# Q and K groups moved between the layer-norm tiles, V as one block behind them, and the sums of w1 beside V

**Profile.** One profiled execution on the slowest core, in us unless ns is written; L12 is line 12 of the kernel. 1 busy time (PEld: TensorE's weight loads), 2 busy tenths in 40 slices (PEclk: granted clock), 3 DMA queues, 4 the chain that ended last, 5 costly groups with the idle time before them and its releaser, 6 DMA issues.

```text
span 1088.1 us, 21110 instructions; the slowest of 8 cores (1073.1 to 1088.1 us)
## 1 busy us (share of the span) xinstructions
PE 943.8 (87%) x6612; PEld 584.6 (54%) x6612; DVE 700.5 (64%) x1173; ACT 520.4 (48%) x1011; POOL 136.0 (12%) x154
## 2 busy tenths in 40 slices
PE   0498969999998777761979999999999999999996
PEld 0243435555555233331768668587684866848632
DVE  2593578888884577765589874654747537475463
ACT  1116237887888356654546427064270642706300
POOL 2230100000000455553000000000000000000000
PEclk9998989999998888885889999999999999999999
DMA  9749599999971345563563501020110201002021
GB/s 184 146 145 283 117 278 239 263 262 256 265 223 47 153 133 185 156 177 125 198 210 110 182 27 53 20 79 20 40 40 20 79 20 54 27 1 79 1 71 46
DMA packets 74669, 136.34 MB, mean 125 GB/s; under 512 B 38338, under 2 KB 42690, under 8 KB 74564
## 3 DMA queue, kind: packets, MB, share of 16 engines
q1 hardware_dynamic: 55668, 126.52, 37.0%
q0 software_dynamic: 18896, 8.49, 6.7%
HBM read 118.31 MB, written 25.17 MB: 132 GB/s over the span
## 4 chain that ended last, share of the span: by engine, by line
PE 46%; DVE 4%; issue 2%; ACT 0%; DVEq 0%; POOL 0%; POOLq 0%; ACTq 0%
PE pA L988 20%; PE pM L1026 18%; PE pC L1004 7%; DVE apar L1190 2%; PE pC L1015 0%; DVE B2all L1172 0%; DVE st L1119 0%; DVE Hi L1217 0%; ACT Hs L1076 0%; DVE x4b L1138 0%; DVE x2re L1132 0%; DVE t16f L1166 0%; PE pC L1010 0%; DVE apar L1182 0%; DVE H2q L1157 0%
## 5 line engine op out<-in xcount | busy, mean ns | idle before, releaser
L988 PE MATMUL pA<-x3w,w1r 128*128 128x258 bf16 x2048 | 274.7, 277 | 4.9 <-POOL x3w L1093 4.7
L1026 PE MATMUL pM<-B2all,H2q 128*128 128x512 fp8e4 x1024 | 226.4, 381 | 2.4 <-DVE x4b L1138 2.4
L1065 ACT CAST Ab<-pA 128x258 bf16<-128x258 f32 x256 | 96.3, 376 | 266.9 <-PE pA L988 263.8
L988 PEld LDWEIGHTS pA<-x3w,w1r 128*128 128x128 fp8e4 x2048 | 200.4, 98 | 38.2 <-issue 5.9
L1190 DVE TENSOR_REDUCE apar<-Hs 128x256 f32<-128x2048 f32 (+2 forms) x40 | 116.5, 2912 | 120.3 <-ACT Hs L1076 118.9
L1026 PEld LDWEIGHTS pM<-B2all,H2q 128*128 128x128 bf16 x1024 | 100.4, 98 | 121.3 <-issue 5.4
L1076 ACT ACTIVATE Hs<-pC,cbs,mwc 128x256 f32<-128x256 f32 x256 | 145.1, 567 | 1.5 <-issue 0.7
L421 ACT ACTIVATE Ex<-pS,negC 128x384 bf16<-128x384 f32 (+1 forms) x256 | 129.5, 567 | 33.8 <-PE pS L319 33.5
L1004 PE MATMUL pC<-Ab,diag 128*128 128x256 bf16 x768 | 125.8, 273 | 0.5 <-ACT Hs L1076 0.5
L765 PE MATMUL po<-wvs,aT 128*128 128x512 bf16 x256 | 74.4, 443 | 10.1 <-ACT aT L782 9.9
L1004 PEld LDWEIGHTS pC<-Ab,diag 128*128 128x128 bf16 x768 | 74.6, 97 | 12.1 <-issue 0.8
(11 more groups left out here) (131 smaller groups left out, 1107.3 us busy)
## 6 DMA issues: line engine op xcount, KB each, us to landing
wst<-w1t SPq DMA_DIRECT2D x64, 512.0 KB, 6.6
wst<-w2t SPq DMA_DIRECT2D x32, 512.0 KB, 6.0
xin<-x SPq DMA_DIRECT2D x16, 512.0 KB, 4.6
xre<-x SPq DMA_DIRECT2D x16, 512.0 KB, 5.6
x2sp<-x2f SPq DMA_DIRECT2D x16, 512.0 KB, 6.1
x2re<-w2t SPq DMA_DIRECT2D x16, 512.0 KB, 4.5
x4b<-w2t SPq DMA_DIRECT2D x16, 512.0 KB, 5.7
x2re<-x2sp SPq DMA_DIRECT2D x16, 512.0 KB, 4.7
```

Source lines behind the costliest of these rows:

```text
L988: ins = e.matmul(pA[n % 2][:, 0:258], w1r[:, d * DH + h * 128:d * DH + (h + 1) * 128], x3w[s % 2][:, d * 260 + 1:d * 260 + 259], start=(d ...
L1026: ins = e.matmul(pM[i * 2 + ofs][:, :], H2q[sm % 2][:, h * TS + i * 128:h * TS + (i + 1) * 128], w2r[:, h * D + ofs * 512:h * D + (ofs + 1 ...
L1065: e.copy(Ab[n % 4][:, :], pA[n % 2][:, 0:258]).then_inc(s_aev, 1)
```

**Starting point.**

- time, median of 3 runs: 1089.11 us (1088.64 to 1092.53)
- the profiled execution: 1089.72 us, span 1088.1 us on the slowest core
- spans of the 8 cores: 1073.1 to 1088.1 us
- TensorE busy: 943.8 us, 87% of the span
- VectorE, ScalarE, GpSimd busy: 700.5, 520.4 and 136.0 us
- written by DMA: 136.34 MB

**Computes.**

```python
h = heads-attention over layernorm(x):  q, k, v = ln(x) @ wq + bq, ln(x) @ wk + bk, ln(x) @ wv + bv
    # 16 heads of 64; each block of 128 queries sees its own and the two neighbouring blocks of keys,
    # masked to |distance| <= 128; softmax; out @ wo + bo
x = x + layernorm(h)
f = bit_linear(silu(conv1d(bit_linear(layernorm(x), w1))), w2)
    # bit_linear: activations rounded to 8 bits by row, weights to -1, 0, 1 by the mean of |w|
x = x + layernorm(f)
```

**Change tried.** The first 12 Q and K groups are made between the tiles: after every fourth tile's transposes come the three groups (Q of pair 0, K of pair 0, Q of pair 1) on those 512 rows. V follows as one block of 32 groups, with the guard sum before its last two tiles. The x loads no longer wait for wv and have four buffers; the first slices of wq and wk are issued at the start, and wv at tiles 6 and 9. All 32 sums of |w1| go beside the V block, 24 on ScalarE and 8 on VectorE; the sign pass starts at unit 4 of the loop instead of unit 12. The loads of wo and of later slices of wq and wk stand where they stood in the program: behind the last V group. Hunks that only rename buffers or semaphores are left out.

```diff
-    VLAG = 5
-    SA = 12
+    SA = 24
+
+    PRO = [q + ofs for q in range(4) for ofs in (0, 4, 8)]
+
+    def qk_pos(G):
+        return PRO.index(G) if G < len(PRO) else G
...
-    xin = [sb(st1, f"xin_{i}", [128, D], F32) for i in range(3)]
+    xin = [sb(st1, f"xin_{i}", [128, D], F32) for i in range(4)]
...
     def piece_used(e, k):
-        if k < SA:
-            e.wait_ge(s_wsA, k + 1)
+        if k >= 32:
+            e.wait_ge(s_wdv, k - SA + 1)
+        elif k % 4 == 3:
+            e.wait_ge(s_wdv, k // 4 + 1)
         else:
-            e.wait_ge(s_wdv, k - SA + 1)
+            e.wait_ge(s_wsA, k - k // 4 + 1)
...
-    MEAN1, MEAN2 = 12, 122
-    for G in range(LEAD // 2):
-        if G == 10:
-            slots.append(("guard", 0))
+    MEAN1, MEAN2 = 4, 104
+    for G in PRO:
         slots.append(("qk", G))
+    slots.append(("guard", 0))
...
         @blk.sync
...
             x_load(2)
-            e.dma_start(out=bvB[:, :], in_=dbv[0:1, :].partition_broadcast(128)).then_inc(s_bv, 16)
+            x_load(3)
...
-            for t in range(3, NT):
-                if t == 4:
-                    e.wait_ge(s_wv, 32)
+            for t in range(4, NT):
                 x_load(t)
-            for k in range(SA):
+            e.dma_start(out=bvB[:, :], in_=dbv[0:1, :].partition_broadcast(128)).then_inc(s_bv, 16)
+            for k in range(32 + 4):
                 w_load(k)
...
         @blk.tensor
...
             def v_rows(t):
                 e.wait_ge(s_tev, 2 * t + 2)
                 for ofs in range(2):
                     g = 2 * t + ofs
-                    if g >= 4:
+                    if g < 2:
+                        e.wait_ge(s_qe, 11 + g)
+                    elif g == 28:
+                        e.wait_ge(s_gr, 1)
+                    elif g >= 4:
                         e.wait_ge(s_vev, g - 3)
...
             def qk_half(G, half):
...
-                    if i == 0:
-                        e.wait_ge(s_wqk[p % 2], 32 * (p // 2 + 1))
+                    if G == 0:
+                        e.wait_ge(s_wq0, 16)
+                    elif G == 4:
+                        e.wait_ge(s_wk0, 16)
+                    elif G == 8:
+                        e.wait_ge(s_wq1, 16)
+                    elif G == 12:
+                        e.wait_ge(s_wk1, 16)
+                    elif i == 0:
+                        e.wait_ge(s_wqk[p % 2], 32 * (p // 2))
...
             e.wait_ge(s_iden, 1)
-            for t in range(NT + VLAG):
-                if t < NT:
-                    x_transposes(t)
-                if t == VLAG:
-                    e.wait_ge(s_wv, 32)
-                if t >= VLAG:
-                    v_rows(t - VLAG)
             e.wait_ge(s_ones, 1)
-            for G in range(LEAD // 2):
-                if G == 10:
+            for t in range(NT):
+                x_transposes(t)
+                if t % 4 == 3:
+                    e.wait_ge(s_tev, 2 * t + 2)
+                    for G in PRO[3 * (t // 4):3 * (t // 4) + 3]:
+                        qk_half(G, 0)
+                        qk_half(G, 1)
+            e.wait_ge(s_wv, 32)
+            for t in range(NT):
+                if t == 14:
                     guard_sum(0)
-                qk_half(G, 0)
-                qk_half(G, 1)
+                v_rows(t)
...
         @blk.scalar
...
             for t in range(NT):
                 x_evac(t)
-                if t >= 10:
-                    for k in (2 * t - 20, 2 * t - 19):
-                        e.wait_ge(s_wld[k % 4], 16 * (k // 4 + 1))
-                        if k >= 1:
-                            e.wait_ge(s_wsA, k)
-                        e.activation(out=wjk[:, :], in_=wst[k % 4][:, :], func=AF.Abs,
-                                     accum_out=wsum[:, k:k + 1]).then_inc(s_wsA, 1)
-            e.wait_ge(s_small, 80)
-            for G in range(LEAD // 2):
-                qk_evac(G)
+                if t == 3:
+                    e.wait_ge(s_small, 80)
+                if t % 4 == 3:
+                    for G in PRO[3 * (t // 4):3 * (t // 4) + 3]:
+                        qk_evac(G)
+            for k in range(32):
+                if k % 4 < 3:
+                    e.wait_ge(s_wld[k % 4], 16 * (k // 4 + 1))
+                    if k >= 1:
+                        e.wait_ge(s_wsA, k - k // 4)
+                    e.activation(out=wjk[:, :], in_=wst[k % 4][:, :], func=AF.Abs,
+                                 accum_out=wsum[:, k:k + 1]).then_inc(s_wsA, 1)
...
         @blk.gpsimd
...
                     if p >= 2:
-                        e.wait_ge(s_qk, 8 * (p - 2) + 8)
+                        e.wait_ge(s_qk, 12 if p == 2 else 8 * (p - 2) + 8)
...
-            for i in range(2):
+            def wqk_first(name, dst, p, signal):
+                e.dma_start(out=dst[p].ap().rearrange("p (i c) -> p i c", i=NC),
+                            in_=dw[name].rearrange("(i p) c -> p i c", p=128)[:, :, p * 128:(p + 1) * 128]
+                            ).then_inc(signal, 16)
+
+            def wv_load(i):
                 e.dma_start(out=wvs.ap().rearrange("p (i c) -> p i c", i=NC)[:, 4 * i:4 * i + 4, :],
                             in_=dw["wv"].rearrange("(i p) c -> p i c", p=128)[:, 4 * i:4 * i + 4, :]
                             ).then_inc(s_wv, 16)
+
+            wqk_first("wq", wqs, 0, s_wq0)
             e.wait_ge(s_ones, 1)
             rstd(0)
+            wqk_first("wk", wks, 0, s_wk0)
             rstd(1)
+            wqk_first("wq", wqs, 1, s_wq1)
             e.dma_start(out=mask01[:], in_=dmask[:, :]).then_inc(s_mask, 16)
             for t in range(2, NT):
                 rstd(t)
-                if t == 2:
-                    wqk_load(0)
-                if t == 4:
-                    wqk_load(1)
+                if t == 6:
+                    wv_load(0)
+                if t == 9:
+                    wv_load(1)
+                if t == 12:
+                    wqk_first("wk", wks, 1, s_wk1)
...
         @blk.vector
...
             def weights():
-                for k in range(SA, 32):
-                    e.wait_ge(s_wld[k % 4], 16 * (k // 4 + 1))
-                    e.reduce_sum(wsum[:, k:k + 1], wst[k % 4][:, :], axis=AXX,
-                                 apply_absolute_value=True).then_inc(s_wdv, 1)
-                    yield
-                for _ in range(LEAD // 2 + MEAN1 - (32 - SA)):
-                    yield
                 for i in range(32):
...
-                if t == VLAG + 2:
-                    e.wait_ge(s_bv, 16)
-                if t >= VLAG + 2:
-                    v_evac(t - VLAG - 2)
-            for t in range(NT - VLAG - 1, NT):
-                v_evac(t)
...
+            for t in range(NT):
+                if t < len(PRO):
+                    qk_max(PRO[t])
+                v_evac(t)
+                if t == 13:
+                    guard_col(0)
+                if t % 2 == 0:
+                    k = 2 * t + 3
+                    e.wait_ge(s_wld[3], 16 * (k // 4 + 1))
+                    e.reduce_sum(wsum[:, k:k + 1], wst[3][:, :], axis=AXX,
+                                 apply_absolute_value=True).then_inc(s_wdv, 1)
             work = weights()
-            for G in range(LEAD // 2):
-                qk_max(G)
-                if G == 9:
-                    next(work, None)
-                    guard_col(0)
-                else:
-                    next(work, None)
...
-                    next(work, None)
+                    if u >= MEAN1:
+                        next(work, None)
```

More of the change, by code:

```diff
@@ L137, in build_nc @@
         "s_idf", "s_bv", "s_small", "s_iden", "s_mask", "s_ones", "s_vones"))
-    s_xin = sems("s_xin", 3)
+    s_xin = sems("s_xin", 4)
     s_l1v, s_l1r, s_l1a, s_l1t, s_tev, s_wv, s_vmm, s_vev = (sem(n) for n in (
@@ L141, in build_nc @@
     s_wqk = sems("s_wqk", 2)
+    s_wq0, s_wk0, s_wq1, s_wk1 = sem("s_wq0"), sem("s_wk0"), sem("s_wq1"), sem("s_wk1")
     s_qk, s_qe, s_mv, s_gmm, s_gr, s_ng, s_ec = (sem(n) for n in (
@@ L187, in slot_free @@
         if r < 2:
-            e.wait_ge(s_vev, 29 + r)
+            return
+        if r in (13, 14):
+            e.wait_ge(s_vev, 43 - r)
             return
@@ L191, in slot_free @@
         if kind == "qk":
-            e.wait_ge(s_qe, i + 1)
+            e.wait_ge(s_qe, qk_pos(i) + 1)
         elif kind == "guard":
@@ L209, in x_load @@
             def x_load(t):
[L210 to L213, removed]
+                if t >= 4:
+                    e.wait_ge(s_l1a, t - 3)
+                e.dma_start(out=xin[t % 4][:], in_=dx[t * 128:(t + 1) * 128, :]
+                            ).then_inc(s_xin[t % 4], 16)
             def w_load(k):
@@ L223, in _ @@
             x_load(2)
-            e.dma_start(out=bvB[:, :], in_=dbv[0:1, :].partition_broadcast(128)).then_inc(s_bv, 16)
+            x_load(3)
             for dst, src in ((bqs, dbq), (bks, dbk), (cbs, dcb), (cws, dcw), (halves, dhalves)):
```

(43 more changed lines are left out.)

**Estimate beforehand.** The prediction took the loop to be bound by TensorE: a start 26 us earlier, less a stall of about 12 us, gave a net gain of 14 us and 1075 us, range 1061 to 1086.

**Effect.** The kernel now needs 0.79% more time.

The kernel became 0.8% slower: 1098.95 us, median of five runs (1095.71 to 1100.94), a ratio of 1.0079 to the kernel before, 95% interval 1.005 to 1.0108. In some executions, whatever the kernel, the cores of one die ran at a lower granted clock and took longer; times and ratios in this document leave those out. The profiled execution took 1098.95 us with a span of 1097.3 us; the eight cores' spans are 1084.1 to 1097.3 us.

The account below looks back on a forecast made before the run.

Parts of the forecast that it names:

- The stall: In the loop at unit 8: wo lands in some 20 us, pair 2's slices some 5 later, needed about 12.5 in; about 12 us lost.
- the gain that the stall was taken from: Before the loop: it begins near 125 us, 26 us earlier than before.
- The start of V: After the tiles: transfers of 28 and 24 us, some 8 for the first tile, three Q and K groups; V starts near 66.
- most of TensorE's wait for normalised tiles: Before the loop: the change removes most of a 40.2 us wait of TensorE for normalised tiles.
- The transfers themselves: Up to the tiles' end: 8.4 MB of x in 28 us, 3.2 MB of wv, wq and wk in 24 us.
- V to its end: V block: 256 matmuls take 53 us, 16.8 MB of w1 beside them 56 us, with some low clock at the start.
- The start of before: Scores in the kernel before: the loop runs from 150.8 to 344.4 us; the 26 us gain refers to this start.
- Q and K work: Between V's end and the loop in the kernel before: 34 us of Q and K work; after the change, nothing.
- The way to the other side that the prediction named: 28.8 MB before the loop at 184 GB/s; w1 sums hold ScalarE and VectorE until 156 us; with stall 1106 us; slower 0.05.
- 0.131 MB per us for all casting transfers: Casting queue before the loop: rate taken from 5.77 MB in 29.3% of 150 us, giving 24 us for 3.2 MB.

**Why the prediction was wrong.**

**The main cause of the slower time is one wait in the loop.** wo is issued when V ends, and the 256 KB slices of wq and wk for pair 2 behind it on the same queue. Before the change 32 us (114.4 to 146.6, means) lay between V's end and the loop, and the slices came in time. Now the loop starts 1.2 us after V, and TensorE waits 14.3 to 18.1 us for the slices on every core at its ninth unit, 15.7 on the mean. With wo, and the slices behind it, held back until the loop in the kernel before, TensorE waited 18.3 to 19.9 us there and the kernel took 1.9% more time, although its loop started 7.7 us earlier. With the slices issued ahead of wo the wait fell to a mean of 1.4 us, and with them issued before V's end to none.

**The stall was seen, and sized too small.** The prediction put it at about 12 us: wo in 20 us, the slices 5 us later, and their first use 12.5 us into the loop. It is 15.7 us. On the slowest core the first use came 13.4 us into the loop, and the slices 29.7 us after wo was issued (137.4 to 167.1) instead of 25. wo itself took 17.5 us (median), so the term that was too small is the time of the slices behind it: some 11 us and not 5, an estimate from these times. The loop grew by 18.8 us: 15.7 us are this wait and 0.7 us more waiting for VectorE. The other 2.4 us were not measured by themselves; after the wait TensorE worked some 5 us at a granted clock of 0.50 (1.2 GHz), which by an estimate costs 2.5 us.

**The step that failed is the gain that the stall was taken from.** The prediction had the loop start 26 us earlier, near 125 us. It starts at 136.3 us, 10.3 us earlier than the mean of before. Three terms are mis-sized:

- The start of V: forecast 66 us, measured 72.4. The prediction said that most of TensorE's wait for normalised tiles would go; it fell only from 38.6 to 27.0 us (means). The transfers themselves were sized well: their sum puts the last tile at 60 us, and on the slowest core its statistics were ready at 61.6. From there to V the sum had 6 us, for the last three Q and K groups; it took 12.5 us, with the last transposes and copies until 67.8 us and the groups partly at a granted clock of 0.50.
- V to its end: 59 us in the sum (56 for the pieces of w1 and some for low clock), measured 62.7. The prediction gave the pieces of w1 0.30 MB per us, what the hardware queue moves while its packets run. On the slowest core the last 28 pieces, 14.7 MB, took from the first sum at 74.9 us to the last at 134.1: 0.25 MB per us of elapsed time. This binds TensorE, since sums and V evacuations stand in one order on VectorE. With half of the pieces left out V took 57.5 us.
- The start of before: 150.8 us was that of the slowest core of one execution; the eight cores lie between 141.0 and 150.8, with a mean of 146.6. The span is set by a core that also had a late start, so part of the forecast gain was a spread between cores.

With the 1.2 us between V and the loop, which the sum left out, these terms make up the missing 15.7 us but for rounding. Gain less loss was forecast as 26 - 12 = 14 us; the mean of the spans became 9.5 us longer (10.3 gained, 18.8 and 1.1 lost, each rounded).

**The 32 us before the loop were not all work.** The prediction called them Q and K work. The 96 matmuls take some 20 us at the V block's rate, an estimate; 8.4 us (mean) were waits for VectorE, which waited for pieces of w1 while wo was moved. With wo held back they fell to 1.1 us. So wo cost the kernel before time as well, in another place.

**The way to the other side that the prediction named** had the loop start at 156 us, with transfers at 184 GB/s and the stall on top. The sums of w1 did wait for their pieces and the stall did come, but the transfers ran at 223 GB/s up to 134 us on the slowest core. A start of 136 us was late enough.

**Removing the stall alone does not make the kernel faster than before.** With the slices issued before V's end the ratio to the kernel before was 1.001 (0.998 to 1.0039), and with the slices ahead of wo at V's end 1.0017 (0.999 to 1.0044). On the slowest core of the changed kernel packets kept the DMA engines busy at 0.91 or more from 80 to 135 us and again from 140 to 168 us, so a transfer that is moved takes the place of another: moved to V's start the slices delay the pieces of w1 and so V (loop start 138.8 and 143.7 us in two executions), and with the slices ahead of it wo lands later, the pieces in the loop are waited for, and the loop takes 203.0 us. With the slices early and half of the first pass over w1 left out, so that there is less to move, the ratio was 0.9884; that kernel leaves out work that is needed. The Trainium skill (DMA: Bandwidth & Descriptors, Rules for kernel authors) says that transfers issued from several engines run on the same 16 DMA engines and interleave; the trace agrees: beside wo and the slices, from 137 to 168 us, pieces took 11.0 and 12.2 us to land, against 6.3 and 6.4 over the whole kernel.

What stays open: why the same program's V ended at 137.7 us in one execution and at 142.5 in another (means), and what a place for the slices inside the V block, not at its start, would give; it was not tried.

**What to carry to other kernels.**

When work is moved out from between two stages, look for transfers that used that gap to arrive: take each transfer that is issued at the end of the first stage, and its place in its queue, and hold its landing against its first use in the second. Where the DMA engines are full, as they were here, moving one transfer ahead delays another, and a stream that shares an in-order engine with evacuations passes its delay on to TensorE. Take start times of a stage from all cores, not from the slowest, before a gain is measured from them.

**What the runs showed of the hardware.**

The casting transfers cost far more DMA time than their written size says, and narrow slices more than wide rows. From 70 to 100 us, with the slices issued before V's end (the second of two executions, core 0):

```profile
q1 hardware_dynamic: 1263, 4.59, 58.4%
q0 software_dynamic: 2334, 0.59, 21.4%
```

The slices' queue moved 0.59 MB in 21.4% of 30 us, 0.09 MB per us; the hardware queue moved 4.59 MB in 58.4%, 0.26 MB per us. From 138 to 155 us in the changed kernel, on its slowest core, the casting queue moved wide rows, those of wo:

```profile
q0 software_dynamic: 898, 1.81, 77.0%
```

That is 1.81 MB in 77.0% of 17 us, 0.14 MB per us. The sizes are those written, in bf16; twice as much is read, so part of the distance to the hardware queue, which does not cast, is in the counting. The prediction had taken 0.131 MB per us for all casting transfers, a mean of wide and narrow ones. Both rates were taken beside other traffic.
